# State space's second half inside the next attention, shared tiles, and the gated block's first steps inside the attention's last job

**Profiler page.** How to read it: one execution, slowest core, us unless ns; L and a number is a source line. 1 busy time by engine, 2 the same in 40 slices (tenths; PEclk the granted TensorE clock), 3 DMA queues, 4 the chain that set the end, 5 groups by cost and what they waited for, 6 DMA issues and landing times. The chain is left out here.

```text
span 3735.2 us, 61586 instructions
## 1 busy us (share of the span) xinstructions
PE 3284.9 (88%) x22796; PEld 2124.6 (57%) x22796; DVE 2270.9 (61%) x4545; ACT 1664.5 (45%) x3072; POOL 1050.5 (28%) x1281
## 2 busy tenths in 40 slices
PE   6888999999988858989685999999999968899998
PEld 3554545545437745655473555555556537778787
DVE  6788787787943466655366766766766525433442
ACT  1136666566662313444431555455555644223222
POOL 1030120301210123443341555545455543000000
PEclk9989999999998978999896999999999989999999
DMA  2031222222214116554205435343344111222111
GB/s 73 1 74 45 68 52 67 54 47 70 55 25 155 67 42 84 84 81 71 72 32 68 70 48 74 49 62 60 59 61 64 32 41 57 74 64 85 59 60 57
DMA packets 144641, 229.59 MB, mean 61 GB/s; under 512 B 40916, under 2 KB 84696, under 8 KB 141400
## 3 DMA queue, kind: packets, MB, share of 16 engines
q1 hardware_dynamic: 129048, 216.21, 28.0%
q10 hardware_dynamic: 15296, 9.45, 1.0%
HBM read 99.39 MB, written 8.91 MB: 29 GB/s over the span
## 5 line engine op out<-in xcount | busy, mean ns | idle before, releaser
L1123 DVE TENSOR_REDUCE a_mp<-bank 128x1 f32<-128x384 f32 (+2 forms) x1280 | 684.2, 590 | 367.3 <-PE bank L972 366.6
L1079 ACT ACTIVATE a_p<-bank 128x512 f32<-128x512 f32 (+1 forms) x1088 | 586.6, 600 | 475.7 <-PE bank L1002 344.2
L1125 DVE TENSOR_REDUCE mx_mp<-bank 128x2 f32<-128x512 f32 (+2 forms) x1088 | 611.2, 621 | 104.2 <-PE bank L972 65.5
L1079 ACT ACTIVATE mx_p<-bank 128x512 f32<-128x512 f32 (+3 forms) x1088 | 524.1, 571 | 268.3 <-PE bank L1002 267.0
L1164 POOL TENSOR_TENSOR a_pair<-a_p 128x512 f32<-128x512 f32 x384 | 490.9, 1309 | 481.5 <-ACT a_p L1079 397.4
L1002 PE MATMUL bank<-a_qs,a_ks 128*128 128x512 f32 (+1 forms) x1088 | 461.1, 439 | 31.1 <-DVE a_mp L1123 12.7
L972 PE MATMUL bank<-a_ks,a_qs 126*128 126x384 f32 (+2 forms) x1280 | 450.4, 396 | 41.9 <-ACT a_v L2035 9.4
L276 POOL TENSOR_TENSOR rs<-ve,neghalf 128x4 f32<-128x4 f32 (+2 forms) x80 | 78.7, 984 | 1101.3 <-DVE ve L271 1057.7
L1002 PEld LDWEIGHTS bank<-a_qs,a_ks 128*128 128x128 f32 (+1 forms) x1088 | 199.4, 187 | 260.8 <-issue 164.4
L972 PEld LDWEIGHTS bank<-a_ks,a_qs 126*128 126x128 f32 x1280 | 247.4, 196 | 124.5 <-DVE a_mp L1123 30.0
L972 PEld LDWEIGHTS bank<-mx_ks,mx_qs 62*128 62x128 f32 x2176 | 180.3, 192 | 186.1 <-issue 133.7
(11 more groups left out here) (308 smaller groups left out, 5591.3 us busy)
## 6 DMA issues: line engine op xcount, KB each, us to landing
sf_raw<-in_h_w SPq DMA_DIRECT2D x64, 512.0 KB, 3.5
a_ks<-a_kh SPq DMA_DIRECT2D x96, 192.0 KB, 4.5
ex_w<-in_L_ffn_w SPq DMA_DIRECT2D x16, 1024.0 KB, 5.8
a_qs<-a_qh SPq DMA_DIRECT2D x64, 256.0 KB, 6.6
mx_ks<-mx_kh SPq DMA_DIRECT2D x192, 64.0 KB, 2.2
a_ks<-a_kl SPq DMA_DIRECT2D x48, 192.0 KB, 5.2
mx_qs<-mx_qh SPq DMA_DIRECT2D x128, 64.0 KB, 2.2
mx_rec<-mx_flat SPq DMA_DIRECT2D x128, 64.0 KB, 2.0
```

Source lines behind the costliest of these rows:

```text
L1079: act.activation(probs[place % len(probs)][0:kp, q0:T], self.bank(part, n, kb, h)[0:kp, q0:T], ACT.Exp, scale=scale).then_inc(*self.frees( ...
L1123: v.tensor_reduce(best[:, j:j + 1, i, s], bank[:, 0:w], AX.X, ALU.max).then_inc(*self.frees(part, n, *at, r))
L1125: v.tensor_reduce(best[:, r:HG:tiled, i, s], bank.rearrange("p (k c) -> p k c", k=HT)[:, :, 0:w], AX.X, ALU.max).then_inc(*self.frees(part ...
```

**Old kernel.**

| what | measured |
|---|---|
| time, median of 3 runs | 3734.82 us (3734.59 to 3739.67) |
| the profiled execution's own time | 3736.43 us |
| its span | 3735.2 us |
| TensorE busy over the span | 3284.9 us (88%) |
| VectorE, ScalarE, GpSimd busy | 2270.9 (61%), 1664.5 (45%), 1050.5 us (28%) |
| TensorE, VectorE busy in 1260 to 1340 us (last experts, first pair of the state space finishing) | 65.7 and 45.9 of 80 us |
| TensorE, VectorE busy in 1500 to 1575 us (`a1`) | 70.24 and 49.82 of 75 us |
| TensorE busy in 1800 to 1860 us (from `a1` to its gated block) | 31.0 of 60 us |
| TensorE busy in 3020 to 3080 us (from `a2` to its gated block) | 32.2 of 60 us |
| TensorE, VectorE busy in 525 to 600 us (mixed attention) | 70.46 and 66.39 of 75 us |

**Computes.**

```python
# state space, for every batch on its own
xc = conv(x, conv_w) + conv_b              # 4 taps along the sequence
delta, B_in, C = split(xc @ in_proj_w.T + in_proj_b)
delta = softplus(delta)
A_bar = exp(delta * A); B_bar = (A_bar - 1) / A * mean_pairs(B_in)
h = scan(A_bar, B_bar)                     # h[t] = A_bar[t] * h[t-1] + B_bar[t]
y = (mean_pairs(C) * h) @ out_proj_w.T + out_proj_b
# x = layernorm(x + y)
# an attention and its gated block, twice (a1, a2)
a = softmax(q @ k.T * D ** -0.5)           # 16 heads of 32; a1 is masked after the softmax
x_out = x + (a @ v) @ li1_w + li1_b
h = gelu(layernorm(x_out) * ln3_g + ln3_b @ li2_w + li2_b)
x = x + x_out + h @ li3_w + li3_b
```

**Patch.** The second pair of the state space is taken out of the experts' scope and given to the planner of `a1` as a chain of steps: those that need a bank of the accumulator memory (turn, in, proj) are a list of their own that may be picked when a bank is idle, the rest are placed after what they need. Their tiles lie in ones of `a1` that are not used yet (the values' and the results' tiles of batch 1, the residual's tile). The first steps of a gated block for batch 0 (load and split of its first weight, statistics, normalization, turn) are laid into the attention's last batch, and the first four of its eight first-layer tiles before the last projection. Large tiles of all blocks lie in a store. In the mixed attention ScalarE copies the turned peaks that VectorE copied, and batch 3 does its cross jobs first and its self jobs last.

```diff
+BATCH_IN = 0, 2, 1, 3
...
+LEAD = 4
+LEAD_AT = {False: ((6, "raw", 0), (9, "stats", 0), (11, "high", 0), (12, "low", 0), (13, "norm", 0), (14, "turn", 0), (14, "turn", 1)),
+           True: ((40, "raw", 0), (41, "stats", 0), (43, "high", 0), (44, "low", 0), (45, "norm", 0), (47, "turn", 0), (48, "turn", 1))}
...
+    def stored(self, i, shape, dt=F32R, at=0):
+        _, a, *b = shape
+        tile = self.store[i, dt][:, at:at + math.prod((a, *b))]
+        return tile.rearrange("p (a b) -> p a b", a=a) if b else tile
...
+        self.store = {}
+        for dt in (F32, F32R):
+            with ExitStack() as scope:
+                for i, n in enumerate((4, 4, 4, 4, 4, 2, 2)):
+                    self.store[i, dt] = sb(ctx if dt == F32R else scope, f"store{i}_{'whole' if dt == F32 else 'round'}", [P, n * T], dt)
...
+        lazy, others = ([step for step in chain if (step[2] in ("turn", "in", "proj")) == bank] for bank in (True, False))
...
+            able = [step for step in lazy if until(step) <= done]
+            if able and at >= STATE_FROM and side.idle and len(side.held) < 2:
+                yield start("full", max(side.next().back_at, *(ready[step] for step in until(able[0])))), policy.beside, lazy
...
+                if kind == "state":
+                    due = max([due, *(ready[step] for step in until((kind, n, *at)))])
                 for engine, ns in load(kind, n, *at):
                     due = pace.matmul("full", ns, due) if engine == "pe" else pace.run(engine, ns, due)
+                ready[kind, n, *at] = due
+                for step in [step for step in others if until(step) <= done]:
+                    others.remove(step)
+                    (engine, ns), *_ = load(*step)
+                    due = max([0.0, *(ready[need] for need in until(step))])
+                    if engine == "dve":
+                        due = max(due, ready["state", "dve"])
+                        ready["state", "dve"] = due + STATE_APART * ns
+                    later_on(due, engine, step)
                 return
...
+            elif steps is lazy:
+                step = next(step for step in lazy if until(step) <= done)
+                lazy.remove(step)
+                yield from give(step)
...
-            elif part == "tops_turned" and summed:
+            elif part == "tops_turned":
...
-            elif part == "tops_turned" and not summed:
-                if n:
-                    v.wait_ge(*has(f"peak{(n - 1) % q_slots}", n - 1))
-                v.wait_ge(*self.full("turn_tops", n))
-                v.tensor_copy(turned[:, :], self.bank("turn_tops", n)[0:2 * HG, :]).then_inc(*self.frees("turn_tops", n))
...
-        jobs = [job(b, kind, 2 * pair + i) for b in range(NB) for kind in ("self", "cross") for pair in range(NG // 2) for i in range(2)]
...
+        jobs = [job(b, kind, 2 * pair + i) for b in range(NB) for kind in (("self", "cross") if b < NB - 1 else ("cross", "self")) for pair in range(NG // 2) for i in range(2)]
...
-        state = self.state_space(scope, psum)
-        next(state)
+        self.load_state()
+        self.load_inputs("a1")
+        state = self.state_beside(scope, psum)
...
-                if late <= at < late + 19:
-                    next(state)
+                if late <= at:
+                    next(state, None)
...
-        for n in range(2):
-            for step in parts:
-                yield
...
+        whole = lambda part, s=0, n=TB: [(part, s, i) for i in range(n)]
+        steps = [whole("turn", 0, KC), whole("turn", 1, KC), [("conv", 0, 0)], [("conv", 0, 1)], [("conv", 1, 0)], [("conv", 1, 1)],
+                 [("residual", 0), ("residual", 1)], whole("in", 0, 3), [], [("softplus",)], [("delta",), ("decay",)], [("scan",)], whole("proj", 0),
+                 [("stats", 0)], [("out", 0), ("park", 0), *whole("proj", 1)], [("stats", 1), ("first stats",)],
+                 [("out", 1), ("park", 1), ("first norm",)], [("first affine",)], [("first own",)]]
+        for step in steps:
+            for part in step:
+                if part[0].startswith("first"):
+                    first(*part)
+                    continue
+                if part == ("turn", 0, 0):
+                    self.nc.tensor.wait_ge(*has("normed", "ex_out", TB - 1))
+                for engine in engines:
+                    engine(*part)
+            yield
     def attention_inputs(self, scope, tag, cross):
...
+        roomy = sb("v", [P, 2 * KC * (T + 2) if not cross else nkb * HD])
...
+            xp, xc = roomy[:, :].rearrange("p (s k t) -> p s k t", s=2, k=KC), ys[1][:, :, :].rearrange("p (s k) t -> p s k t", s=2)
+            bt, cc = (xb[:, TB // 2 * i:TB // 2 * i + TB // 2, :].rearrange("p i c -> p (i c)") for i in range(2))
+            u = StateSet(xp, xc, *(xp[:, i // 2, i % 2, 0:T] for i in range(4)), xc[:, 0, 0, :], bt, xc[:, 0, 1, :], cc)
+            state = self.state_space(1, u, lambda: self.spare)
...
+        state_chain = [] if cross else [("state", s, kind, i) for kind, ss, n in (
+            ("edges", 1, 1), ("turn", 2, KC), ("conv", 2, KC), ("residual", 2, 1), ("in", 1, 3), ("softplus", 1, 1), ("delta", 1, 1),
+            ("decay", 1, 1), ("scan", 1, 1), ("proj", 2, TB), ("stats", 2, 1), ("out", 2, 1), ("park", 2, 1)) for s in range(ss) for i in range(n)]
...
+        lead = self.mlp_lead(tag)
+        lead_free = {"raw": (14, 5), "high": (14, 8), "low": (13, nkb - 1), "norm": (14, nkb - 1), "turn": (14, nkb - 1)} if cross else {
+            "raw": (11, nkb - 1), "high": (12, nkb - 1), "low": (13, nkb - 1), "norm": (13, nkb - 1), "turn": (14, nkb - 1)}
...
+                return {"turn": [("pe", 440), ("act", 1200)], "conv": [("dve", 2300)], "residual": [("pool", 2600)], "edges": [("pool", 900)],
+                        "in": [("pe", 3400), ("dve", 610 if u else 1300)], "softplus": [("act", 3800)], "delta": [("dve", 4200)],
+                        "decay": [("act", 1900)], "scan": [("dve", 5500)], "proj": [("pe", 430), ("dve", 350)], "park": [("sp", 610)]
...
-            nc.vector.wait_ge(*self.freed("residual", tag, 0, TB - 1))
-            self.moments(lambda t: self.X[:, t, :], TB, "in", tag, 0)
-            self.rsqrt(TB, "in", tag, 0)
-            self.fence(("root", "in", tag, 0))
+            self.fence("parts_made", "mlp_f", ("weight_low", f"{tag}_li2_w"), ("filled", "mlp_x", 0, KC - 1), *(("filled", "mlp_f", 0, i) for i in range(LEAD)))
...
+    def mlp_lead(self, tag):
+        pe, act, v, sp = self.nc.tensor, self.nc.scalar, self.nc.vector, self.nc.sync
+        has, x = self.has, self.batch(self.X, 0)
+        Lead = namedtuple("Lead", "w2 xh whole nh nl")
+        w2 = self.stored(0, [P, KC, FF], F32), self.stored(1, [P, KC, FF]), self.stored(2, [P, KC, FF])
+        xh, whole = self.stored(3, [P, TB, C], F32), [self.stored(3, [P, T], F32, at) for at in (2 * T, 3 * T)]
+        nh, nl = (self.stored(4, [P, KC, T], F32R, at) for at in (0, 2 * T))
+        self.lead = Lead(w2, xh, whole, nh, nl)
+        name = f"{tag}_li2_w"
...
+        def pe_part(kind, i, free):
+            if kind == "turn":
+                pe.wait_ge(*has("normed", "in", tag, 0))
+                bank = self.take(self.spare, "mlp_x", 0, i)
+                pe.wait_ge(*self.empty("mlp_x", 0, i))
+                for t in range(TB):
+                    m = pe.transpose(bank[:, P * t:P * t + P], xh[:, t, P * i:P * i + P], self.ident[:, :])
+                m.then_inc(*self.fills("mlp_x", 0, i))
+            elif kind == "f":
+                if i == 0:
+                    pe.wait_ge(*has("weight_low", name))
+                    pe.wait_ge(*has("parts_made", 0, "x", KC - 1))
+                fs = slice(P * i, P * i + P)
+                bank = self.take(self.spare, "mlp_f", 0, i)
+                pe.wait_ge(*self.empty("mlp_f", 0, i))
+                self.split_product(bank[:, :], [((w2[1][:, k, fs], w2[2][:, k, fs]), (nh[:, k, :], nl[:, k, :]))
+                                                for k in range(KC)]).then_inc(*self.fills("mlp_f", 0, i))
+        def act_part(kind, i, free):
...
+            if kind == "high":
+                act.wait_ge(*has(f"{name}_landed"))
+                if free:
+                    act.wait_ge(*free)
+                act.activation(w2[1], w2[0], ACT.Copy).then_inc(*self.up("weight_high", name))
...
+            elif kind == "stats":
+                for t in range(TB):
+                    v.wait_ge(*self.freed("residual", tag, 0, t))
+                self.moments(lambda t: x[:, t, :], TB, "in", tag, 0)
+                self.rsqrt(TB, "in", tag, 0)
...
-        w2 = self.raw_weight(scope, f"{tag}_li2_w", [P, KC, FF])
+        w2 = lead.w2
...
+            if b == 0 and part[0] in ("stats", "norm", "turn", "turned"):
+                continue
...
+            if part[0] != "f" or b or part[1] >= LEAD:
+                pe_part(b, *part)
```

(75 more changed lines are left out.)

364 lines of the change are left out of this document (207 added, 157 removed).

**After the run.** New time over old: 0.9958, so close to no change.

| | before | after |
|---|---|---|
| median of 6 runs each | 3737.22 us (3734.59 to 3740.37) | 3721.66 us (3714.41 to 3728.74) |
| ratio, 95% interval | | 0.9958 (0.9945 to 0.9970) |
| profiled execution, own time / span | 3736.43 / 3735.2 us | 3714.41 / 3713.2 us |
| TensorE, VectorE, ScalarE, GpSimd busy | 3284.9, 2270.9, 1664.5, 1050.5 us | 3287.6, 2260.2, 1679.6, 1058.4 us |

The account below looks back on a forecast made before the run. TensorE was taken to bound the attentions, but not the joints, where chains over VectorE, ScalarE and GpSimd leave it idle or at half clock. Sum: 3735 - 20 - 32 - 5 = 3678 us, range 3645 to 3712 us.

Parts of the forecast that it names:

- The second pair's old place, 40 us: Joint between experts and first attention: without the state space's second pair the fence comes about 40 us earlier.
- The pair's price in the attention, 20 us: In a1: the moved work costs 12 to 15 us of matmuls plus 5 us for collisions; net gain 20 us.
- The gated blocks' first steps, 32 us: Ends of a1 and a2: first-layer tiles fill the quotient wait, batch 0's normalization wait goes; 16 us each, 32 less.
- take little from the last job: Last jobs of the attentions: the gated blocks' new steps cost little there; no size given.
- The mixed attention, 5 us: Mixed attention: copies of turned peaks leave VectorE for a freer ScalarE; some 5 us less, with the swapped order.
- The store of tiles by itself moves no work: Large tiles of all blocks: keeping them in a store moves no work; no time was put on it.
- The strongest case against: Attentions: misjudged state chain stalls TensorE behind VectorE, shared tiles delay loads; 40 us lost, near 3750 us; slower 0.08.

**Why the prediction was wrong.**

The forecast was 3678 us (3645 to 3712), 57 us under 3735; measured were 3721.7 against 3737.2 us, 15.6 us less, ratio 0.9958 (0.9945 to 0.9970). The direction was right. The main cause: the state space's second pair, moved into the next attention (`a1`), cost 38.6 us there (3721.7 with it, 3683.1 us with it left out), which is all that its old place had cost (37.5 us), where I had allowed 20 us. That is 21 of the 41 us by which the forecast is too good. The rest of the change won 17.4 us (3700.5 and 3683.1 us with the pair left out of both kernels) where I had 37: I had put at little or nothing what the moved steps take in the attentions' last jobs (11 us) and what the new places of the tiles cost (10 us).

The steps, one by one:

- **The second pair's old place, 40 us: right.** With the pair left out of the kernel before, the time fell by 37.5 us, and in the trace of after the first attention begins 39.4 us sooner relative to the experts' end.
- **The pair's price in the attention, 20 us: failed, and this is the main step.** I had added its matmuls (12 to 15 us) and 5 us for collisions with VectorE's work. It cost 38.6 us. Missing was a wait inside TensorE's queue. The planner chooses a bank by when it believes it came back, and never wrote that down for steps laid beside the jobs; five of the chain's eight projections were thus put on a bank that VectorE had still to read, and the eight took 12.8 us, at a clock mostly granted at 1.2 GHz. With the banks noted, and the order of the matmuls the same to the last one, they took 4.6 us and the kernel 3706.3 us, 15.4 us less. What was left, 23 us, was near the 20 of the forecast; what it is made of was not traced to its end. It is not VectorE's load as such: leaving out 6 us of its work in the chain changed nothing (3707.1 for 3706.3 us). Laying the chain later made the kernel 20 us slower, probably since batch 1 needs its tiles.
- **The gated blocks' first steps, 32 us: right at the joints by their sum, too good for the last jobs.** They won 16.5 and 16.4 us behind the last weights, 16 each as forecast. One term was too large: I had said that the four first-layer tiles, 24 matmuls of 430 ns, fill 10 us of the wait for the quotient. A matmul starts before the one ahead of it has ended, so the 24 took 5.8 us and the wait fell by 5.7, from 9.2 to 3.5 us. The wait for normalized rows behind `a1`'s last weights fell from 10.6 to 3.2 us, and the wait for fence and weights (6.2 us) gave way to one for ScalarE (6.1 us). And I had written that the steps "take little from the last job"; they took 3.8 us of `a1`'s and 7.2 us of `a2`'s, so 22 or 23 us were left. In `a2`'s last job TensorE then waited 3.6 us for pair sums that were at hand before.
- **The mixed attention, 5 us: right by its sum, and by luck.** It ended 8.4 us sooner, and the experts lost 3.9 of that. I had given the 5 us to the copies of the turned peaks that leave VectorE. With the copies back on VectorE the block ended at 1094.7 us, as in the kernel after (1094.5), so they did not bring it. Its first weights already came 6.6 us sooner, with the copies on either engine; what brought that was not tested.
- **"The store of tiles by itself moves no work": true, and still it cost 10 us.** In the last block the tiles of the two operands of a hidden layer's split matmul start at addresses that differ by a multiple of 4096 bytes (the slices that one matmul reads, by a multiple of 512); with the store they lay 800 bytes off that. The 1536 matmuls of its two hidden layers started every 234 instead of 227 ns and the gate's 384 every 235, 14 us by those medians and 12 by the means (233.4 and 227.0 ns); some 2 us, by an estimate from these figures, come back because the clock was granted at 1.2 GHz for 15.4 instead of 19.4 us. The block took 533.4 instead of 523.4 us. Moved back to multiples of 4096 they started every 227 ns, and 32 bytes of padding in the kernel before brought 234 ns and made it 10 us slower. The Trainium skill (SBUF — State Buffer, Operand start alignment) asks for start addresses at multiples of the element size, and says that its runs timed nothing; all the places here obey that, so this rule does not tell them apart.

By the traces: 39.4 us won before `a1`, 16.5 and 16.4 behind the attentions and 4.5 up to the experts' end; lost 41.9 in `a1` (31.8 of it the chain's), about 3 in `a2` up to its last weights and 10.0 in the last block. That leaves 22 us in the profiled executions, and 15.6 in the medians.

The strongest case against, a state chain behind which TensorE stands in order, was the mechanism that came, though not through VectorE's load but through one bank; that bank took 15 of the chain's 38.6 us. The same fault was in the kernel before: noting every bank's return, with the order of the matmuls unchanged, gave 3675.8 us there (62.8 us less) and 3643.4 us in the kernel after. So the change is worth 32 us once the fault is gone, about half the forecast. I could not have read its whole size from the profile before, but its sign was there: searches of the mixed attention waiting 12 times, 7.7 us in all, for VectorE to add a projection (`mx_xb`), while the planner was supposed to have seven banks to choose from.

**What to carry to other kernels.**

When work is moved into a stage that is planned, price it by its chain of banks and not by busy time alone: a matmul, a read, and the next matmul into the same bank is a round trip, 1.3 to 1.9 us here where projections on changing banks followed each other by 0.4 us. Where a planner picks resources by a time of return, check that every kind of step writes it; look in the list of waits for a first matmul that waits for the reader of something unrelated (here a search behind a projection's addition). The Trainium skill (PSUM — Partial Sum Buffer, Summary: rules for kernel authors) says to target a different bank while one is being read, and to guard by bank. It says so for correct results; here the kernel's semaphores guard every bank, and the traces show what the guard costs in time when the bank is the same: 12.8 against 4.6 us for eight projections. After a change of memory layout compare the start-to-start spacing of matmuls that were not touched.

**What the runs showed of the hardware that was not expected.**

- Where operands lie in a partition changes the pace of matmuls with rounded 4-byte operands (128x128 by 128x512): in the last block 227 ns from start to start when the two operands of a matmul lie a multiple of 512 bytes apart (the hidden layers' tiles start multiples of 4096 apart, the gate's in the kernel before 39.5 times 4096, with the same 227 ns), 234 ns when they are 32 or 800 bytes off that. At 832 bytes off, with both at multiples of 64, it was 230 ns in the mean for the hidden layers and 233 ns for the gate. Plain 4-byte matmuls (`w3` in the last block, the experts) kept 216 ns, in either layout. Which property of the addresses counts was not settled.
- The granted clock in the last block went with the spacing. From its first to its last matmul it was at 1.2 GHz for 15.3 to 16.6 us in the ten runs at 234 ns, for 19.3 to 22.2 us in the three kernels at 227 ns made from the one before, for 25.6 to 26.5 us in the three with the activations moved back, and for 29.2 us in the one padded behind the store. What TensorE did before each fall inside the block is the same: it had waited 2.0 us for VectorE's low parts at the start of a hidden layer, which it does eight times. Three of the eight waits are followed by a fall in the kernel after, four in the kernel before, six with the activations moved and seven in the padded one. Why a wait is followed by a fall in one kernel and not in another was not tested. The block's length so moved by less than the spacing says.
